# A neighbourhood attention and mixture-of-experts kernel: its prologue and first iteration written anew

### Which function is being tuned?

```python
xn = _layernorm(x)                                    # (x - mean) / sqrt(var + 1e-5)
# attention: 16 heads of 8, each token looks at 7 neighbours of its own sequence
q, k, v = xn @ w_q + b_q, xn @ w_k + b_k, xn @ w_v + b_v
scores = einsum('bhsd,bhskd->bhsk', q, k_window) * 8 ** -0.5   # -inf outside the sequence
out_a = einsum('bhsk,bhskd->bhsd', softmax(scores), v_window) @ w_o + b_o
# experts: top 2 of 8, inner width 64
gates = softmax(top_2(xn @ Wg.T + bg))
out_e = sum over the 2 chosen e of gates[e] * 2 * (gelu(xn @ W1[e].T) @ W2[e].T)
x + out_a + out_e
```

### What was edited?

The program of every engine is written anew up to the start of iteration 1.

- The first group's input comes in two DMAs of half a group, and its statistics, scale, normalisation and transposes go by halves.
- For the halo and the groups 0 to 4, VectorE computes variance and shift in 5 + 1 small instructions (`variance`, `shift_row`), and GpSimd only the power of -0.5 (`inverse_root`). Groups from 5 on keep the old way.
- Subtracting the last row of the weights is now a matmul with a constant matrix, and ScalarE copies its bank to the high part. Two weight DMAs of before are gone, the bias row comes by itself, and the output weights load after the second group of the input.
- The halo's positions are projected between the two halves of group 0's and after it, and no longer use a bank of `qbank`.
- The groups 0 to 2 are turned in the output banks (`ybank`) and not in `front`.
- The normalisation of group 2 goes from VectorE to ScalarE, the splitting of the biases from VectorE to GpSimd, the first probabilities from GpSimd to VectorE; the choice of group 1 stands ahead of the scores of group 0.
- 12 warm-up transposes in place of 48, and 8 more after the first group's.

The core of the diff (the rest of it is the semaphores that go with it, and the removal of the tests for iteration 0 from the bodies):

```diff
+    c[:, C_LESS:C_LESS + FREE] = np.eye(P)[:, :FREE]
+    c[FREE, C_LESS:C_LESS + FREE] = -1
     return c
...
+        def turned(n):
+            return ybank if n < 3 else front
...
-            sp.dma_start(X[:, 0:GROUP, :], x_view[:, 0:GROUP, :]).then_inc(s_x, 16)
+            for h in range(2):
+                rows = slice(h * HALF, (h + 1) * HALF)
+                sp.dma_start(X[:, rows, :], x_view[:, rows, :]).then_inc(s_x0[h], 16)
             sp.wait_ge(s_halo0, 1)
             for a, b in ((1, 16), (16, P)):
                 src = x_tok[a * PER - REACH:b * PER - REACH, :].rearrange("(p j) h -> p j h", j=PER)
...
-            with sp.Fori(1, GROUPS) as n:
-                sp.wait_ge(s_x, 16 * n)
-                sp.dma_start(X[:, bass.ds(n * GROUP, GROUP), :],
-                             x_view[:, bass.ds(n * GROUP, GROUP), :]).then_inc(s_x, 16)
+            for row in (0, 32):
+                sp.dma_start(bias_raw[row:row + 1, :], bass.AP(bo.tensor, 0, [[0, 1], [0, HALF], [1, DIM]]))\
+                    .then_inc(s_bias, 16)
+            for n in range(1, GROUPS):
+                if n == 1:
+                    sp.wait_ge(s_x0[1], 16)
+                else:
+                    sp.wait_ge(s_x, 16 * (n - 1))
+                rows = slice(n * GROUP, (n + 1) * GROUP)
+                sp.dma_start(X[:, rows, :], x_view[:, rows, :]).then_inc(s_x, 16)
+                if n == 1:
+                    sp.dma_start(w_out[:], wo).then_inc(s_w2in, 16)
+                    sp.dma_start(w2_sb[:], w2.rearrange("(c p) n -> p c n", p=P)).then_inc(s_w2in, 16)
...
+            def inverse_root(i, rows, a, b):
+                pool.wait_ge(s_var, VAR_STEPS * (i + 1))
+                rstd = rows[3]
+                nc.gpsimd.tensor_tensor(rstd[:, a:b], rstd[:, a:b], minus_half[:, 0:b - a], ALU.pow)\
+                    .then_inc(s_pow, 1)
...
-            scale_group(0)
-            scale_and_shift(halo_rows, HALO, s_halo_rstd, 0, (s_halo_stat, 1), s_halo_norm)
-            scale_group(1)
-            scale_group(2)
+            inverse_root(0, group_rows, 0, HALF)
+            inverse_root(1, group_rows, HALF, GROUP)
+            inverse_root(2, halo_rows, 0, HALO)
+            pool.wait_ge(s_pow, 3)
+            pool.wait_ge(s_bias, 16 * 2)
+            pool.wait_ge(s_zero, 3)
+            nc.gpsimd.tensor_copy(bias_r[0:1, :], bias_raw[0:1, :]).then_inc(s_bias_r, 1)
+            nc.gpsimd.tensor_copy(bias_hi[32:33, :], bias_raw[32:33, :]).then_inc(s_bias_hi, 1)
+            pool.wait_ge(s_bias_hi, 1)
+            nc.gpsimd.tensor_tensor(bias_r[32:33, :], bias_raw[32:33, :], bias_hi[32:33, :].bitcast(f32),
+                                    ALU.subtract).then_inc(s_bias_r, 1)
+            pool.wait_ge(s_bias_r, 2)
+            inverse_root(3, group_rows, 0, GROUP)
             weigh(0)
-            scale_group(3)
-            for t in range(GROUPS):
+            inverse_root(4, group_rows, 0, GROUP)
+            inverse_root(5, group_rows, 0, GROUP)
+            pool.wait_ge(s_top, TOP_STEPS * 2)
+            gated(0, 0)
+            gated(0, 1)
+            weigh(1)
+            inverse_root(6, group_rows, 0, GROUP)
+            for t in range(1, GROUPS):
                 body(t)
...
             act.dma_start(const_sb[:], const).then_inc(s_const, 16)
             act.dma_start(wp_raw, w_proj).then_inc(s_wp, 16)
-            act.dma_start(wp_last, wp_end).then_inc(s_wp, 16)
+            act.dma_start(proj_row, b_proj).then_inc(s_wp, 16)
             act.dma_start(w1_raw, w1).then_inc(s_w1, 16)
-            act.dma_start(w1_last, w1_end).then_inc(s_w1, 16)
-            act.dma_start(bias_raw, bass.AP(bo.tensor, 0, [[0, 64], [0, HALF], [1, DIM]])).then_inc(s_bias, 16)
-            act.dma_start(w_out[:], wo).then_inc(s_w2in, 16)
-            act.dma_start(w2_sb[:], w2.rearrange("(c p) n -> p c n", p=P)).then_inc(s_w2in, 16)
...
+                    act.wait_ge(s_w1_lo if h else s_wp_lo, 1)
+                else:
                     act.wait_ge(s_exp, 2 * (t - 1) + h + 1)
-                elif h == 0:
-                    act.wait_ge(s_halo_kv_sb, HALO)
...
-                    gates_in(t + 1)
-                if active(t):
-                    attention_in(t, 0)
+                attention_in(t, 0)
                 if active(t + 1):
                     hidden(t + 1, (6, 7))
-            transposed_in(0, 0)
+            act.wait_ge(s_wp_less, 1)
+            act.activation(wp_hi[:], qbank[0][:, 0:W_ALL], ACT.Copy).then_inc(s_wp_hi, 1)
+            transposed_in(0, 0, (0,))
+            act.wait_ge(s_w1_less, 1)
+            act.activation(w1_hi[:], qbank[1][:], ACT.Copy).then_inc(s_w1_hi, 1)
+            transposed_in(0, 0, (1,))
             normalise_halo()
-            group_in(0)
-            act.wait_ge(s_w2in, 16 * 2)
-            act.activation(w2_sb[:], w2_sb[:], ACT.Copy, scale=SCALING).then_inc(s_w2_scaled, 1)
+            group_in(0, range(0, 4))
             halo_high_part()
-            gate_exp(0)
-            hidden(0, (0, 1, 2))
+            group_in(0, range(4, 8))
             halo_in()
             for h in range(2):
                 q_in(0, h)
-            hidden(0, range(3, 2 * CHUNKS))
+            gate_exp(0)
+            hidden(0, (0, 1))
             transposed_in(1, 1)
+            act.wait_ge(s_w2in, 16 * 2)
+            act.activation(w2_sb[:], w2_sb[:], ACT.Copy, scale=SCALING).then_inc(s_w2_scaled, 1)
             gates_in(0)
+            hidden(0, (2, 3, 4, 5))
             group_in(1)
+            normalise(2)
+            hidden(0, (6, 7))
+            scores_in(0)
             transposed_in(2, 0)
-            for t in range(GROUPS):
+            gate_exp(1)
+            group_in(2, range(0, 5))
+            exponentials(0, 0)
+            group_in(2, (5,))
+            exponentials(0, 1)
+            group_in(2, (6, 7))
+            hidden(1, range(0, 4))
+            for h in range(2):
+                q_in(1, h)
+            normalise(3)
+            hidden(1, range(4, 7))
+            gates_in(1)
+            attention_in(0, 0)
+            hidden(1, (7,))
+            for t in range(1, GROUPS):
                 body(t, t % 2)
             attention_in(GROUPS - 1, 1)
...
+            def variance(i, rows, a, b):
+                st6, n_mean, dif, rstd, shift = rows
+                done = VAR_STEPS * i
+                c = slice(a, b)
+                nc.vector.tensor_tensor(dif[:, c], st6[:, c, 1], st6[:, c, 4], ALU.subtract).then_inc(s_var, 1)
+                nc.vector.scalar_tensor_tensor(rstd[:, c], st6[:, c, 2], DIM * EPS, st6[:, c, 5], ALU.add, ALU.add)\
+                    .then_inc(s_var, 1)
+                nc.vector.tensor_tensor(n_mean[:, c], st6[:, c, 1], st6[:, c, 4], ALU.add).then_inc(s_var, 1)
+                dve.wait_ge(s_var, done + 1)
+                nc.vector.scalar_tensor_tensor(dif[:, c], dif[:, c], 0.25, dif[:, c], ALU.mult, ALU.mult)\
+                    .then_inc(s_var, 1)
+                dve.wait_ge(s_var, done + 4)
+                nc.vector.scalar_tensor_tensor(rstd[:, c], rstd[:, c], 1 / DIM, dif[:, c], ALU.mult, ALU.add)\
+                    .then_inc(s_var, 1)
+            def shift_row(i, rows, a, b):
+                st6, n_mean, dif, rstd, shift = rows
+                dve.wait_ge(s_pow, i + 1)
+                nc.vector.scalar_tensor_tensor(shift[:, a:b], n_mean[:, a:b], -0.5, rstd[:, a:b], ALU.mult, ALU.mult)\
+                    .then_inc(s_shift, 1)
+            def half_statistics(h):
+                dve.wait_ge(s_x0[h], 16)
+                for j in range(h * HALF, (h + 1) * HALF):
+                    last = nc.vector.bn_stats(group_rows[0][:, j, :], X[:, j, :])
+                last.then_inc(s_stat0, 1)
+                dve.wait_ge(s_stat0, h + 1)
+            def half_normalise(h):
+                rstd, shift = group_rows[3:]
+                dve.wait_ge(s_shift, h + 1)
+                for j in range(h * HALF, (h + 1) * HALF):
+                    last = nc.vector.tensor_scalar(xn[:, j, 0:FREE], X[:, j, 0:FREE], rstd[:, j:j + 1],
+                                                   shift[:, j:j + 1], ALU.mult, ALU.add)
+                if h == 1:
+                    last.then_inc(s_xn, 1)
+                else:
+                    last.then_inc(s_xn0, 1)
+            def halo_statistics():
+                dve.wait_ge(s_halo, 16 * 4)
+                for j in range(HALO):
+                    last = nc.vector.bn_stats(halo_rows[0][:, j, :], XH[:, j, :])
+                last.then_inc(s_stat0, 1)
+                dve.wait_ge(s_stat0, 3)
+            def early_statistics(n):
+                dve.wait_ge(s_x, 16 * n)
+                for j in range(GROUP):
+                    last = nc.vector.bn_stats(group_rows[0][:, j, :], X[:, n * GROUP + j, :])
+                last.then_inc(s_stat0, 1)
+            def early_variance(n):
+                dve.wait_ge(s_stat0, n + 3)
+                dve.wait_ge(s_xn, n)
```

(187 more changed lines are left out.)

166 lines of the change are left out of this document (70 added, 96 removed).

### What did one profiled run look like?

One profiled execution on the slowest core, in us unless ns is written; L12 is line 12 of the kernel. 1 busy time (PEld: TensorE's weight loads), 2 busy tenths in 40 slices (PEclk: granted clock), 3 DMA queues, 4 the chain that ended last, 5 costly groups with the idle time before them and its releaser, 6 DMA issues.

```text
span 285.8 us, 5077 instructions
## 1 busy us (share of the span) xinstructions
PE 258.2 (90%) x1848; PEld 239.4 (84%) x1848; DVE 260.1 (91%) x348; ACT 171.1 (60%) x431; POOL 212.2 (74%) x246
## 2 busy tenths in 40 slices
PE   2878888886879999999999999999999999999685
PEld 2877678875779989998899889988999899899585
DVE  3669789989999999999999999999999999899992
ACT  1088874983637956596667964795476544834200
POOL 1874416969799999969997999767977699739610
PEclk9979799999999999999999999999999999999979
DMA  7744529200930391049102850257016800390101
GB/s 228 187 144 150 149 42 211 47 0 24 198 78 3 121 219 35 0 129 220 24 3 79 183 112 2 78 141 156 0 70 141 164 2 0 130 226 20 73 0 75
DMA packets 13796, 27.64 MB, mean 97 GB/s; under 512 B 1102, under 2 KB 3148, under 8 KB 13772
## 3 DMA queue, kind: packets, MB, share of 16 engines
q1 hardware_dynamic: 12108, 25.82, 36.6%
q10 hardware_dynamic: 1664, 1.50, 2.1%
HBM read 22.87 MB, written 4.46 MB: 96 GB/s over the span
## 4 chain that ended last, share of the span: by engine, by line
PE 24%; POOL 23%; DVE 22%; DMA 16%; issue 7%; ACT 4%; SPq 1%; POOLq 0%; DVEq 0%
POOL hid L426 14%; DMA spread_gates<-gates_dram 11%; PE chain L1052 7%; DVE prod L749 5%; PE front L1020 5%; PE ybank L998 5%; DVE qbank L758 4%; DVE prod L814 4%; DMA gates_dram<-gT 3%; POOL g_sum L391 3%; DMA prod<-in_x_dram 2%; PE front L939 2%; PE chain L1020 2%; POOL X L382 2%; DVE group_st L666 2%
## 5 line engine op out<-in xcount | busy, mean ns | idle before, releaser
L426 POOL TENSOR_TENSOR hid<-hid,spread_gates 128x512 f32<-128x512 f32 x64 | 84.8, 1360 | 17.7 <-DMA spread_gates<-gates_dram 17.6
L814 DVE TENSOR_TENSOR prod<-sc,KV 128x3584 f32<-128x3584 f32 (+1 forms) x22 | 63.9, 2929 | 1.6 <-POOL sc L415 1.6
L749 DVE TENSOR_TENSOR prod<-qbank,KV 128x3584 f32<-128x3584 f32 x16 | 62.1, 3886 | 2.9 <-ACT qbank L551 1.6
L998 PEld LDWEIGHTS ybank<-w_sb,hid 128*128 128x128 f32 x512 | 59.7, 192 | 0.7
L1052 PE MATMUL chain<-const_sb,prod 128*128 128x128 f32 x448 | 53.4, 278 | 7.1 <-DVE prod L814 7.0
L998 PE MATMUL ybank<-w_sb,hid 128*128 128x128 f32 x512 | 59.7, 275 | 0.0
L1052 PEld LDWEIGHTS chain<-const_sb,prod 128*128 128x128 f32 x448 | 51.0, 144 | 9.6 <-issue 4.3
L415 POOL TENSOR_TENSOR sc<-sc,srec 128x448 f32<-128x448 f32 x16 | 27.0, 1692 | 11.2 <-DVE srec L806 11.2
L566 ACT ACTIVATE oT_sb<-chain 128x512 f32<-128x512 f32 x16 | 9.6, 598 | 41.8 <-PE chain L1052 41.8
L536 ACT ACTIVATE hid<-front 128x512 f32<-128x512 f32 x48 | 28.1, 598 | 6.8 <-PE front L1020 3.7
L758 DVE TENSOR_REDUCE qbank<-prod 128x448 f32<-128x3584 f32 x8 | 31.2, 3894 | 0.2
(11 more groups left out here) (137 smaller groups left out, 527.9 us busy)
## 6 DMA issues: line engine op xcount, KB each, us to landing
spread_gates<-gates_dram SPq DMA_DIRECT2D x32, 512.0 KB, 8.6
X<-in_x_dram SPq DMA_DIRECT2D x8, 512.0 KB, 3.6
out_dram<-X SPq DMA_DIRECT2D x7, 512.0 KB, 2.7
out_dram<-X SPq DMA_DIRECT2D x2, 256.0 KB, 2.1
prod<-in_x_dram SPq DMA_DIRECT2D x2, 168.0 KB, 5.6
prod<-in_w_dram ACTq DMA_DIRECT2D x1, 256.0 KB, 6.2
prod<-in_w_end_dram ACTq DMA_DIRECT2D x1, 256.0 KB, 7.0
w_sb<-in_w_dram ACTq DMA_DIRECT2D x1, 256.0 KB, 8.3
```

Of the source, the lines that this page charges most:

```text
L426: nc.gpsimd.tensor_tensor(hid[:, i, :], hid[:, i, :], spread_gates[:, m, h * HD:(h + 1) * HD], ALU.mult).then_inc(s_hidg, 1)
L749: nc.vector.tensor_tensor(spread(prod[h][:, 0, 0:1], [DIM, WINDOW], [WINDOW * DIM, HALF], [1, DIM]), spread(qbank[h][:, 0:1], [0, WINDOW], ...
L814: last = nc.vector.tensor_tensor(spread(prod[h][:, 0, first * DIM:first * DIM + 1], [HD, WINDOW], [HEAD_DIM, pairs], [1, HEAD_DIM]), sprea ...
L998: last = nc.tensor.matmul(ybank[h][:, j * DIM:(j + 1) * DIM], hid[:, h * CHUNKS + m, j * P:(j + 1) * P], w2_sb[:, m, :], start=False, stop ...
```

### How fast was the old version?

| | before |
|---|---|
| time, median of 3 (lowest to highest) | 287.55 us (286.54 to 287.66) |
| the profiled execution: time, its span | 287.63 us, 285.8 us |
| PE busy | 258.2 us, 90% |
| VectorE (DVE) busy | 260.1 us, 91% |
| GpSimd (POOL) busy | 212.2 us, 74% |
| ScalarE (ACT) busy | 171.1 us, 60% |
| mean granted TensorE clock | 0.982 |

### What did the forecast say?

VectorE was taken to bound the kernel from iteration 1 on, with TensorE close behind. First product 3.4 us sooner, 44 us to iteration 1 and 209.8 us after it unchanged: about 284.2 us, range 281.0 to 287.4.

### Did it help?

The edit saved 2.6% of the run time.

| | before | after |
|---|---|---|
| time, median (lowest to highest) | 287.3 us of 4 (286.54 to 287.66) | 280.17 us of 4 (279.07 to 280.35) |
| ratio, 95% interval | | 0.9744 (0.9705 to 0.9782) |
| the profiled execution: time, its span | 287.63 us, 285.8 us | 279.07 us, 277.3 us |
| PE busy | 258.2 us, 90% | 254.1 us, 92% |
| VectorE busy | 260.1 us, 91% | 258.8 us, 93% |

A forecast was written before the change was run, and what follows sets the result against it.

The forecast's parts named there:

- What bounds it: From iteration 1 on: VectorE binds, busy 123.66 of 128 us, with TensorE close behind at 127.07; these iterations unchanged.
- The carry-over: From iteration 1's start at 76.00 to the end of the 285.8 us span: 209.8 us, kept unchanged.
- The first product at 28.5 us: Start of the first product: about 28.5 instead of 31.90, 3.4 us sooner.
- Idle time of VectorE: Up to the first product: some 4 us less idle through halves, small operations in its own queue, fewer weight loads.
- The three waits that the forecast listed: VectorE before the first product: 2.64 us for the halo's DMA, 2.09 for GpSimd's shift, 1.57 for ScalarE's query copy.
- The splits of weights and biases: Before the first product: these leave VectorE, some 3.5 us.
- A round of tiny instructions: Added on VectorE: six tiny instructions at 1 us a round, four rounds before the first product, three after it.
- The stretch from the first product to iteration 1: 44.1 us up to 76.00: removed and added work cancel, so 44 us stay.
- The slow tiny step: Group 1's choice, 1.32 us while GpSimd gates: the choice leaves that time, saving about 2.5 us in all.
- The gates' path: Spreading DMAs, first at 40.37: the transpose before starts some 4 us sooner, so the path should not hold the rest.
- The rival: VectorE's added instructions wait, first product no sooner, second stretch 2 us longer: 289.5 us; slower by over 0.5%: chance 0.10.

### Why the forecast of 284.2 us was too high

**The cause of the measured gain.** The kernel went from 287.3 to 280.17 us because its first attention product starts sooner: at 24.13 us instead of 31.90, 7.8 of the 8.5 us between the two traces. Ahead of that product three in-order queues meet: VectorE's own, GpSimd's (scale and shift), and ScalarE's (halo, queries) with TensorE's behind it. The change shortened all of them. What each part costs when it alone is undone in the new kernel:

| undone by itself in the new kernel | time | slower than 280.17 us by | first product starts at (new kernel: 24.13) | iteration 1 starts at (new kernel: 67.27) |
|---|---|---|---|---|
| halo and queries behind the exponential, table load and three GELUs again | 284.84 us | 4.7 us | 29.86 | 72.99 |
| scale and shift of the first groups on GpSimd again | 284.91 us | 4.7 us | 27.64 | 71.97 |
| groups 1 and 2 turned in the front banks, behind all hidden values | 281.97 us | 1.8 us | 24.19 | 70.15 |
| first group whole instead of by halves | 281.63 us | 1.5 us | 27.90 | 71.00 |

Together that is 12.7 us, of a gain of 7.1. The medians are of different sessions, in which the kernel before moved by 0.6 us, so the last two rows are rough. The starts are read from one execution each, and those of the second and the fourth row are the slowest that ran. Put alone into the old kernel, the new order gained nothing (288.52 us beside 287.17), and order and banks together were slower (289.34 beside 286.71 by the medians; 0.3 to 1.1% by the interval). The parts are limits side by side, not terms of a sum: lifting one alone shows the next, and putting one back alone costs all by which it sticks out. That the order and the scale each cost 4.7 us is shown by those runs, TensorE's clock included. Not tried were the move of the scale alone in the old kernel, and, by themselves in either, three more parts of the change: the splitting of weights and biases off VectorE (3.8 us of its queue), the warm-up, and the earlier choice of group 1.

**What bounds it: right.** The forecast carried over 209.8 us from the start of iteration 1 (76.00) to the end of the span. After, it was 277.3 - 67.27 = 210.0 us. That VectorE is what binds those iterations does not follow from the busy times that the forecast gave for it: of 128 us TensorE was busy 127.07 and VectorE 123.66. The carry-over did not need it.

**The first product at 28.5 us: the step that failed.** It came at 24.13. Its sum was idle time, splits and tiny instructions. All three came out better than it said, a fourth term was missing, and the order of the queues, which the largest of them hangs on, was not among its reasons:
- Idle time of VectorE ahead of it was to fall by 4 us. It fell by 5.8, from 10.8 us (0.92 + 3.21 + 2.64 + 2.09 + 0.33 + 1.57) to 5.0 (0.91 + 2.48 + 1.59). The three waits that the forecast listed, 6.3 us together, went entirely, and a wait for the halo grew from 0.33 to 1.59. Its reasons were halves, small operations in VectorE's own queue and fewer weight loads; the order on ScalarE's queue was not among them. The 1.57 us of waiting for queries looked small only because VectorE was late itself. With the old order put back and all else new, the same wait is 5.62 us, the idle time is 10.5 us (0.91 + 2.34 + 1.58 + 5.62), no less than in the old kernel, and the product starts at 29.86: later than the 28.5 forecast. A drop of TensorE's clock to 0.50 from 26 to 28 us is in that trace too. So the fall of 4 us in idle time was not had by the reasons given for it, and that the forecast came as near as it did is in part luck.
- The splits of weights and biases were to free 3.5 us; they freed 3.8 (5.05 to 1.24 us of VectorE's timeline).
- A round of tiny instructions was put at 1 us, four rounds at 4. Each variance took 0.50 to 0.53 us and the four shifts 1.1 in all: 3.1.
- The statistics of the third group, 1.63 us, moved from ahead of the first product to behind it. This stands in the diff and was not counted.

-5.8 - 3.8 + 3.1 - 1.6 is -8.1 us, against the 7.8 us by which the product came sooner.

**The stretch from the first product to iteration 1, forecast unchanged at 44 us: nearly right, in part by luck.** It went from 44.1 to 43.1 us although those statistics, which the forecast did not count, came in with 1.64 us. The choice of group 1 took 3.0 us instead of 5.8, as it no longer runs beside GpSimd's multiplications, and the idle time of 1.28 and 0.77 us fell to 0.20 and 0.33. The slow tiny step (1.32 us in the choice of group 1) was forecast to vanish and did, but another one took its place: the shift at 42.40 takes 1.24 us instead of 0.16. The Trainium skill, "SBUF — State Buffer", section "SBUF: two separate sides", says that VectorE and GpSimd share a port pair as an exclusive lock; this trace agrees in so far as the instruction is slow just where GpSimd's multiplications, 1.27 us each, begin. That the port is the reason was not isolated.

**The gates' path, forecast 4 us sooner: right in direction, short in size.** The DMAs that spread the gates over the partitions start at 32.64 instead of 39.70, 7.1 us sooner, and so never held the rest.

**The rival, 289.5 us by tiny instructions that wait on one another: did not happen.** VectorE's busy time in the whole kernel even fell by 1.3 us.

**The clock: not in the forecast.** Before, TensorE waited 1.68 us ahead of the first projections and was granted 0.50 from 18 to 20 us, the lower of its two levels (1.2 GHz); after, its clock stayed full from 6 to 28 us. Three of the new kernels with one part undone (order, scale, halves) show such a drop again ahead of the first product. Its share of the gain was not measured by itself, but it can be bounded. In 34 executions of the old kernel a mean clock higher by 0.01 went with a time shorter by 1.2 us (a line fitted to them), which between 0.982 and 0.994 gives an estimate of 1.4 us; whether the clock made them shorter or a common cause did, the fit cannot say. The fastest of them, 285.36 us at 0.988, is still 5.0 us above the slowest execution of the new kernel (280.35), so most of the gain is not the clock's.

### What carries over to other kernels?

Where several in-order queues meet at one instruction, read each queue to that point and write down when each would be ready by itself; the idle time before the instruction shows only the last of them, and a small wait there can hide 5 us on the queue behind. A change that moves all of them together can win more than any of its parts, and a trial of one part in the old kernel can show no gain although the part is needed. List, too, what a reordering takes out of the stretch as well as what it puts in.

### What did the runs show of the hardware that was not expected?

- Dependent tiny instructions are cheap on VectorE: five with two waits on 128x4 to 128x8 values take 0.50 to 0.53 us. GpSimd needs 0.28 us for each dependent step of the same kind (in the new kernel with scale and shift on GpSimd again), and for the power alone 1.01 us with 4 columns, 1.32 with 6 and 1.64 with 8.
- A slightly longer pause of TensorE can go with a clock drop behind it that costs more than the pause. In the old kernel TensorE waits 2.06 us for the gates in iteration 1, its clock stays full from 88 to 92 us and it does 27 matmuls in them; with order and banks changed, in the slowest execution of ten, it waits 2.78 us, is granted a mean of 0.72 and does 18. ScalarE's copies of the projections then begin 0.98 us apart instead of 0.54, and iteration 1 takes 32.15 us instead of 30.32. That the longer pause made the clock fall was not isolated.
- The end of the kernel has such a stretch too: from 276 to 280 us the clock was 0.89 in the profiled execution of the old kernel and 0.50 in that of the old kernel with the order alone changed, again the slowest of its ten, and VectorE's wait for the last output was 3.40 us in the latter instead of 2.21.
